# Mask rows rounded in the keys' second half, the first key half copied directly behind the key weights, and more clearings on GpSimd, in the opening of a fused attention kernel

## The chip, the cores and the metric

The kernel runs on one core of one Trainium2 chip. The metric is the device time in microseconds. Three runs of the kernel before gave 1230.65, 1237.00 and 1239.38 us, median 1237.0. The profile comes from one further execution, of 1231.46 us.

## The reference

A block on 16 samples of 112 tokens with 256 features, with a context of 375 tokens per sample. Cross attention with 16 heads of 16 features comes first; it has a scale `tau` per sample and an additive mask `delta` per key. Self attention with 8 heads of 128 features follows, in which values and outputs are mixtures of two of eight experts per head.

```python
x = x + xcond(layernorm(x), ctx, ctx, tau, delta, Wq, bq, Wk, bk, Wv, bv, Wo, bo)
x = x + ffn(layernorm(x), q_w, k_w, v_w, o_w, sel_v_w, sel_o_w, route_scale)

# xcond
q, k, v = split(query @ Wq.T + bq), split(key @ Wk.T + bk), split(value @ Wv.T + bv)
scores = einsum('bhqd,bhkd->bhqk', q, k) * tau + delta
p_attn = softmax(scores / sqrt(16))
return einsum('bhqk,bhkd->bhqd', p_attn, v) @ Wo.T + bo
```

## The kernel before

Three blocks run one after the other: `cross_block` (cross attention), `attend_block` (routing, values and self attention) and `output_block` (the output experts). Only `cross_block` is touched.

`cross_block` is written for the five engines separately. Each has a program of its own, and semaphores tie them together. Every engine walks through `step(b)` for b from -2 to 17, and each step has 12 units. In step b the engines work on the softmax of sample b, on the row maxima of sample b + 1 and on the projections of sample b + 2. Samples are loaded one further ahead. An instruction that waits holds back all that stands behind it on its engine, so the written order is the order of the work.

Keys and queries are kept in two parts, a high part (rounded) and a low part (the rest). `k_project(b, m)` computes key half m (128 features) in PSUM on TensorE. `k_high` (L390 to L394) rounds it to `kh[:, m]` on ScalarE, with the bias `bk` from the small loads. `k_low` (L500 to L503) puts the rest into `kl[:, m]` on VectorE. `x_transpose` turns the normalised input `xn`, `x_copy` (L384) copies it from PSUM to `xt` on ScalarE, and `q_project` reads that. `q_scaled` on VectorE adds the bias and multiplies by `tau4`; `q_high` on ScalarE and `q_low` on GpSimd split it.

The scores read stacked operands: `kst` holds 16 rows of the high part, 16 of the low part and 16 of the high part again for each half, then two mask rows; `qst` is its partner for the queries. SyncE copies the parts there by DMA: `stack_k(b, half)` issues four copies, for the first three samples after `fixed_rows(b)` with three more, and `stack_q(b)` issues six. The stacked buffers have gaps that have to be zero. The semaphores `zeros0` to `zeros2` count two clearings each, one of `kst` and one of `qst`. GpSimd clears buffers 1 and 2 (`clear`, L311), VectorE buffer 0. GpSimd also fills the value buffers `vf` with ones.

The mask makes a detour through DRAM (`dscr`). It is loaded as `d_in`, scaled by VectorE to `d_q` (L620), rounded by ScalarE to `d_hi` (L475), and its rest goes to `d_lo` on VectorE (L623). `d_hi` and `d_lo` have no storage of their own: they lie in the first 16 partitions of `kh[:, 0]` and `kl[:, 0]` (L162), the first key half. So the first key half of sample 0 may only be written once both have been read, which is what the waits on `d_out` (48, three writes) do on ScalarE (L477) and VectorE (L627). SyncE writes them (L252 to L257), and itself waits for `d_out` at L258 before its first step.

The weights `wk` and `wv` are rounded by `weight_rounded` (ScalarE) and their rest is taken by `weight_rest` (VectorE).

Of the kernel before, what the change touches and what calls it, by code (L numbers as in the profile page):

```python
# [16 lines left out]
F32 = mybir.dt.float32  # L17
# [5 lines left out]
B, S, D = 16, 112, 256  # L23
SK, KC = 375, 125
NC = SK // KC
SKP = SK + SK % 2
# [94 lines left out]
def cross_block(nc, t, dr):  # L121
# [5 lines left out]
    with ExitStack() as ctx:  # L127
# [34 lines left out]
        d_in, d_q, d_hi, d_lo = pf[0][0:B, 0:SKP], pf[1][0:B, 0:SKP], kh[0:B, 0], kl[0:B, 0]  # L162
# [22 lines left out]
        def has(b):  # L185
            return 0 <= b < B
# [86 lines left out]
        def _(pool):  # L273
# [10 lines left out]
            def q_low(b):  # L284
                pool.wait_ge(s["q_hi"], b + 1)
                if b:
                    pool.wait_ge(s["q_in"], 96 * b)
                g.tensor_tensor(ql[:], qf[:], qh[:].bitcast(F32), ALU.subtract).then_inc(s["q_lo"], 1)
# [22 lines left out]
            def clear(i):  # L311
                g.memset(kst[i][:].bitcast(F32), 0.0).then_inc(s[f"zeros{i}"], 1)
                g.memset(qst[i][:].bitcast(F32), 0.0).then_inc(s[f"zeros{i}"], 1)
# [8 lines left out]
            g.memset(vf[2][:], 1.0).then_inc(s["v_ones"], 1)  # L322
            q_low(0)
            clear(2)
# [20 lines left out]
        def _(act):  # L345
# [44 lines left out]
            def k_high(b, m):  # L390
                if b:
                    act.wait_ge(s[f"k_in{m}"], 64 * b)
                act.wait_ge(s["kp"], KD * b + m + 1)
                a.activation(kh[:, m], PS[:, 6, 0:SKP], ACT.Identity, bias=bk[:, m:m + 1]).then_inc(s["k_hi"], 1)  # L394
# [38 lines left out]
            def step(b):  # L433
                for u in range(UN):
# [7 lines left out]
                    if u == 0 and has(b + 2):  # L442
                        k_high(b + 2, 0)
                    if u == 1 and has(b + 1):
                        load_values(b + 1)
                    if u == 1 and has(b + 2):
                        x_copy(b + 2)
# [20 lines left out]
            def weight_rounded(n):  # L468
                act.wait_ge(s[n + "_in"], 16)
                a.copy(flat(w_hi[n]), flat(w_full[n])).then_inc(s["w_hi"], 1)  # L470

            c_high(0)
            weight_rounded("wk")
            act.wait_ge(s["d_q"], 1)
            a.copy(d_hi, d_q).then_inc(s["d_hi"], 1)  # L475
            weight_rounded("wv")
            act.wait_ge(s["d_out"], 48)  # L477
# [4 lines left out]
        def _(dve):  # L482
# [93 lines left out]
            def step(b):  # L576
                for u in range(UN):
                    if u == 0 and has(b):
                        max_low(b, 1)
                    if u == 0 and has(b + 2):  # L580
                        k_low(b + 2, 0)
# [36 lines left out]
            v.memset(qst[0][:].bitcast(F32), 0.0).then_inc(s["zeros0"], 1)  # L618
            dve.wait_ge(s["small_in"], 96)
            v.tensor_scalar(d_q, d_in, 0.25, None, ALU.mult).then_inc(s["d_q"], 1)  # L620
            v.tensor_scalar(tau4[:], tau4[:], 0.25, None, ALU.mult).then_inc(s["tau"], 1)
            dve.wait_ge(s["d_hi"], 1)
# [4 lines left out]
            dve.wait_ge(s["d_out"], 48)  # L627
# [1046 lines left out]
```

## Time and profile before

| what | us |
|---|---|
| runs, lowest, median, highest | 1230.65, 1237.0, 1239.38 |
| profiled execution | 1231.46 |
| its span, first to last instruction | 1229.6 |
| TensorE matmuls busy | 1110.4 |
| VectorE busy | 916.3 |
| ScalarE busy | 461.3 |
| GpSimd busy | 194.0 |

The span is what the profiler saw between the first and the last instruction; 1.9 us of the execution lie around it. Busy times add up what each engine did. An engine whose busy share is small can still set the pace in a stretch where the others wait for it. The timeline tells when each instruction started and how long it took; behind it stands in brackets the idle time before it, with what ended that. PE is TensorE, DVE is VectorE, ACT is ScalarE, POOL is GpSimd, and SPq and ACTq are the DMA issues of SyncE and ScalarE. The windows give the same busy times for a stretch, with the granted TensorE clock (1.00 is 2.4 GHz, 0.50 is 1.2 GHz) and the mean busy share of the 16 DMA engines.

### The profile page before, as it was taken

How to read it: one execution, taken by the hardware profiler on the slowest of the kernel's cores; microseconds unless marked ns; L12 is line 12 of the kernel's file. 1: busy time of each engine (PE TensorE's matmuls, PEld its weight loads, DVE VectorE, ACT ScalarE, POOL GpSimd, SP SyncE). 2: the span in 40 equal slices, each digit the busy share in tenths (PEclk: the TensorE clock that was granted, in tenths of full speed). 3: DMA queues.
4: the chain of work that ended last, by engine and by line, in shares of the span. 5: the costliest groups of instructions: out<-in, count | busy, mean ns of one | idle time of the engine just before them, and what ended most of it. 6: DMA issues, size and time to landing. Idle time of an engine off the chain costs nothing. (4 is left out here: it accounts for less than half of the span.)

```text
span 1229.6 us, 21925 instructions
## 1 busy us (share of the span) xinstructions
PE 1110.4 (90%) x7682; PEld 946.9 (77%) x7682; DVE 916.3 (75%) x2016; ACT 461.3 (38%) x1128; POOL 194.0 (16%) x177
## 2 busy tenths in 40 slices
PE   3788888888876999999999999989879999999998
PEld 2577676777765777888888889989867888888887
DVE  4576767677744789798688766666479889889997
ACT  2144444445442323322222223443543334334443
POOL 5132323232321300000000003433311000000000
PEclk9699999999986999999999999999989999999999
DMA  5778878777726111100100124548485775775753
GB/s 120 132 122 147 126 148 138 147 122 148 115 59 197 66 50 35 50 27 28 55 18 18 54 81 126 147 133 236 136 263 173 231 240 179 230 241 188 234 189 111
DMA packets 169911, 161.63 MB, mean 131 GB/s; under 512 B 61132, under 2 KB 162208, under 8 KB 169824
## 3 DMA queue, kind: packets, MB, share of 16 engines
q1 hardware_dynamic: 156976, 143.97, 45.7%
q10 hardware_dynamic: 12848, 16.53, 5.2%
q8 instruction: 52, 0.85, 0.3%
q14 instruction: 35, 0.29, 0.1%
HBM read 113.71 MB, written 22.53 MB: 111 GB/s over the span
## 5 line engine op out<-in xcount | busy, mean ns | idle before, releaser
L1547 PE MATMUL ps<-c_ow,c_wh 128*128 (+1 forms) x896 | 318.9, 401 | 12.4 <-DVE c_wl L1502 12.3
L1548 PE MATMUL ps<-c_ow,c_wl 128*128 (+1 forms) x896 | 252.3, 282 | 0.0
L1159 DVE SCALAR_TENSOR_TENSOR b_acc<-ps,b_gate,b_acc 128x128 f32<-128x128 f32 x672 | 184.6, 342 | 55.1 <-ACT b_acc L1044 54.1
L1547 PEld LDWEIGHTS ps<-c_ow,c_wh 128*128 128x128 f32 x896 | 170.4, 190 | 55.4 <-issue 11.2
L1486 ACT CAST c_wh<-ps 128x512 fp32r<-128x512 f32 x224 | 131.5, 588 | 192.0 <-DVE ps L1508 152.5
L1289 PE MATMUL ps<-v_hi,b_x2r 128*128 128x512 f32 x560 | 184.3, 400 | 2.6 <-DVE b_acc L1159 2.6
L1548 PEld LDWEIGHTS ps<-c_ow,c_wl 128*128 128x128 f32 x896 | 170.9, 191 | 0.0
L1502 DVE TENSOR_TENSOR c_wl<-ps,c_wh 128x512 fp32r<-128x512 f32 x224 | 153.7, 687 | 19.7 <-ACT c_wh L1486 11.0
L1044 ACT ACTIVATE b_acc<-ps,b_gate 128x128 f32<-128x128 f32 x224 | 80.8, 370 | 231.3 <-PE ps L1289 205.4
L1508 DVE TENSOR_TENSOR ps<-c_cx,c_gb 128x512 f32<-128x512 f32 x224 | 154.1, 711 | 17.9 <-DMA c_gb<-gscr 12.2
L569 DVE TENSOR_REDUCE a_nm<-ps 112x2 f32<-112x750 f32 x128 | 119.6, 935 | 62.2 <-PE ps L702 62.1
L431 ACT ACTIVATE a_pf<-ps 125x448 f32<-125x448 f32 x192 | 101.3, 548 | 83.3 <-PE ps L727 82.5
L1289 PEld LDWEIGHTS ps<-v_hi,b_x2r 128*128 128x128 f32 x560 | 106.4, 190 | 29.0 <-DVE b_acc L1159 3.5
L1289 PE MATMUL ps<-v_lo,b_x2r 128*128 128x512 f32 x280 | 111.5, 398 | 0.0
L1289 PE MATMUL ps<-b_late_hi,b_x2r 128*128 128x512 f32 x336 | 110.6, 396 | 0.0
L727 PE MATMUL ps<-a_qst,a_kst 128*125 128x224 f32 x384 | 84.8, 311 | 21.2 <-DMA a_qst<-a_mx 11.0
L981 POOL TENSOR_TENSOR b_att<-b_att,b_rden 112x896 f32<-112x896 f32 x16 | 26.9, 1684 | 407.1 <-DVE b_rden L1187 407.1
L702 PE MATMUL ps<-a_kst,a_qst 114*112 114x376 f32 x256 | 74.0, 372 | 17.1 <-DVE a_nm L569 14.9
L1306 PE MATMUL ps<-b_x2a,b_qk_hi 128*128 128x224 f32 x512 | 88.6, 277 | 0.0
L727 PEld LDWEIGHTS ps<-a_qst,a_kst 128*125 128x125 f32 x384 | 60.3, 193 | 33.6 <-ACT a_pf L431 28.9
L1306 PE MATMUL ps<-b_x2a,b_qk_lo 128*128 128x224 f32 x256 | 72.9, 285 | 8.5 <-DVE b_qk L1181 8.5
L1306 PEld LDWEIGHTS ps<-b_x2a,b_qk_hi 128*128 128x128 f32 x512 | 78.8, 194 | 0.0
(155 smaller groups left out, 1668.9 us busy)
## 6 DMA issues: line engine op xcount, KB each, us to landing
c_gb<-gscr SPq DMA_DIRECT2D x56, 1024.0 KB, 5.1
a_kst<-a_kh SPq DMA_DIRECT2D x64, 188.0 KB
c_ow_full<-in_ow SPq DMA_DIRECT2D x8, 1024.0 KB, 7.3
vscr<-b_acc SPq DMA_DIRECT2D x14, 512.0 KB, 2.6
b_vb<-vscr SPq DMA_DIRECT2D x16, 448.0 KB, 4.3
cscr<-b_cs SPq DMA_DIRECT2D x32, 224.0 KB, 2.5
c_cx<-cscr SPq DMA_DIRECT2D x7, 1024.0 KB, 5.8
a_kst<-a_kl SPq DMA_DIRECT2D x32, 188.0 KB
```

Of the source, the lines that this page charges most:

```text
L431: a.activation(pf[n % RING][:], PS[0:KC, 2 + n % 2, 0:4 * S], ACT.Exp).then_inc(s["p"], 1)
L569: v.tensor_reduce(nm[:, n, :, g % QUAD], PS[0:S, 0:2, 0:SK], AX.X, ALU.max, negate=True).then_inc(s["mx"], 1)
L727: m = mm(PS[0:KC, 2 + n % 2, j * 2 * S:(j + 1) * 2 * S], kst[b % 3][:, i, KC * c:KC * c + KC], qst[b % 3][:, i], start=True, stop=True)
L1044: a.activation(acc[i % 2][:, half, h], PS[:, bank(i, n), 0:P], ACT.Copy, scale=gate[:, H * (i - GROUPS[group(i)][0]) + h, e:e + 1]).then_i ...
L1159: v.scalar_tensor_tensor(out=acc[i % 2][:, half, h], in0=PS[:, bank(i, n), k * P:(k + 1) * P], scalar=gate[:, H * (i - GROUPS[group(i)][0] ...
L1289: m = mm(PS[:, bank(i, n)], x2r[:, i % X2_RING, l, k], expert_columns(r, k, h, half * 512), start=(c == 0), stop=(c == 5))
L1306: ins = mm(PS[:, m % 2, 2 * j * S:2 * (j + 1) * S], l[:, k, c], x2a[p % 2][:, r, k], start=(n == 0), stop=(n == 5))
L1486: a.copy(wh[q][:], w[q]).then_inc(s["w_hi"], 1)
L1502: v.tensor_tensor(wl[q][:], w[q], wh[q][:].bitcast(F32), ALU.subtract).then_inc(s["w_lo"], 1)
L1508: v.tensor_tensor(w[q], spread(cx[slot][:, h], 1, 2), gb[odd][:, 2 * q:2 * q + 2], ALU.mult).then_inc(s["w"], 1)
L1547: mm(PS[:, 4 + 2 * slot + i], wh[q][:, e, r], ow[:, he], start=(first and e == 0), stop=False, skip_group_check=True)
L1548: m = mm(PS[:, 4 + 2 * slot + i, 0:D], wl[q][:, e, r], ow[:, he, 0], start=False, stop=False, skip_group_check=True)
```

## The change

`d_hi` and `d_lo` now lie in `kh[0:B, 1]` and `kl[0:B, 1]`, the second key half. The wait for `d_out` is taken from ScalarE's and VectorE's openings. It stands in `k_high(0, 1)` alone now, so ahead of the second half's rounding for sample 0. `k_high(0, 0)` and `x_copy(0)` move on ScalarE ahead of the rounding of the mask, with a wait for the small loads before them (`bk` is needed). `k_low(0, 0)` moves on VectorE ahead of the low part of the mask. The clearing of `qst[0]` moves from VectorE to GpSimd, and `clear(2)` moves on GpSimd ahead of `q_low(0)`. SyncE's and TensorE's programs stay as they were.

```diff
--- before.py
+++ after.py
@@ -159,7 +159,7 @@
         mr = sb("mr", [4 * QUAD, S], F32R)
         mx = [sb(f"mx{n}", [4 * QUAD, S], F32R) for n in range(2)]
         pf = [sb(f"pf{i}", [KC, 4 * S]) for i in range(RING)]
-        d_in, d_q, d_hi, d_lo = pf[0][0:B, 0:SKP], pf[1][0:B, 0:SKP], kh[0:B, 0], kl[0:B, 0]
+        d_in, d_q, d_hi, d_lo = pf[0][0:B, 0:SKP], pf[1][0:B, 0:SKP], kh[0:B, 1], kl[0:B, 1]
         od = sb("od", [128, 4 * S])
         rs = sb("rs", [S, XH]); af = sb("af", [S, D])
         x2 = sb("x2", [S, D])
@@ -320,8 +320,9 @@
             inverse_root(0)
             g.memset(vf[1][:], 1.0).then_inc(s["v_ones"], 1)
             g.memset(vf[2][:], 1.0).then_inc(s["v_ones"], 1)
+            g.memset(qst[0][:].bitcast(F32), 0.0).then_inc(s["zeros0"], 1)
+            clear(2)
             q_low(0)
-            clear(2)
             c_low(1)
             inverse_root(1)
             q_low(1)
@@ -390,6 +391,8 @@
             def k_high(b, m):
                 if b:
                     act.wait_ge(s[f"k_in{m}"], 64 * b)
+                elif m:
+                    act.wait_ge(s["d_out"], 48)
                 act.wait_ge(s["kp"], KD * b + m + 1)
                 a.activation(kh[:, m], PS[:, 6, 0:SKP], ACT.Identity, bias=bk[:, m:m + 1]).then_inc(s["k_hi"], 1)
 
@@ -439,11 +442,11 @@
                     if u == 0 and has(b + 3):
                         load_ctx(b + 3)
                         load_x(b + 3)
-                    if u == 0 and has(b + 2):
+                    if u == 0 and has(b + 2) and b + 2 > 0:
                         k_high(b + 2, 0)
                     if u == 1 and has(b + 1):
                         load_values(b + 1)
-                    if u == 1 and has(b + 2):
+                    if u == 1 and has(b + 2) and b + 2 > 0:
                         x_copy(b + 2)
                     if u == 2 and has(b - 1):
                         load_residual(b - 1)
@@ -471,10 +474,12 @@
 
             c_high(0)
             weight_rounded("wk")
+            act.wait_ge(s["small_in"], 96)
+            k_high(0, 0)
+            x_copy(0)
             act.wait_ge(s["d_q"], 1)
             a.copy(d_hi, d_q).then_inc(s["d_hi"], 1)
             weight_rounded("wv")
-            act.wait_ge(s["d_out"], 48)
             for b in range(-2, B + 2):
                 step(b)
 
@@ -577,7 +582,7 @@
                 for u in range(UN):
                     if u == 0 and has(b):
                         max_low(b, 1)
-                    if u == 0 and has(b + 2):
+                    if u == 0 and has(b + 2) and b + 2 > 0:
                         k_low(b + 2, 0)
                     if u in S_AT and has(b + 1):
                         maximum(b + 1, S_AT.index(u))
@@ -615,16 +620,15 @@
             stats(0)
             weight_rest(0)
             norm(0)
-            v.memset(qst[0][:].bitcast(F32), 0.0).then_inc(s["zeros0"], 1)
             dve.wait_ge(s["small_in"], 96)
             v.tensor_scalar(d_q, d_in, 0.25, None, ALU.mult).then_inc(s["d_q"], 1)
             v.tensor_scalar(tau4[:], tau4[:], 0.25, None, ALU.mult).then_inc(s["tau"], 1)
+            k_low(0, 0)
             dve.wait_ge(s["d_hi"], 1)
             v.tensor_tensor(d_lo, d_q, d_hi.bitcast(F32), ALU.subtract).then_inc(s["d_lo"], 1)
             weight_rest(1)
             dve.wait_ge(s["tau"], 1)
             dve.wait_ge(s["keep"], 1)
-            dve.wait_ge(s["d_out"], 48)
             for b in range(-2, B + 2):
                 step(b)
```

VectorE, from the normalisation of the first input (`a_xn`) to the second key half. Before:

```order
L498 TENSOR_SCALAR a_xn<-a_xin,a_mv,a_rstd 112x256 [waits a_rstd]
L618 MEMSET a_qst 128x1792
L620 TENSOR_SCALAR a_pf<-a_pf 16x376 [waits a_small_in]
L621 TENSOR_SCALAR a_tau<-a_tau 128x16
L623 TENSOR_TENSOR a_kl<-a_pf,a_kh 16x376 [waits a_d_hi]
L610 TENSOR_TENSOR a_wv_lo<-a_wv_lo_full,a_wv_hi 128x512 [waits a_w_hi]
L502 SCALAR_TENSOR_TENSOR a_kl<-ps,a_bk,a_kh 128x376 [waits a_d_out,a_k_hi,a_keep,a_tau]
L519 TENSOR_SCALAR a_qf<-ps,a_bq,a_tau 128x112 [waits a_qp]
L519 TENSOR_SCALAR a_qf<-ps,a_bq,a_tau 128x112
L502 SCALAR_TENSOR_TENSOR a_kl<-ps,a_bk,a_kh 128x376 [waits a_k_hi]
```

and after:

```order
L503 TENSOR_SCALAR a_xn<-a_xin,a_mv,a_rstd 112x256 [waits a_rstd]
L624 TENSOR_SCALAR a_pf<-a_pf 16x376 [waits a_small_in]
L625 TENSOR_SCALAR a_tau<-a_tau 128x16
L507 SCALAR_TENSOR_TENSOR a_kl<-ps,a_bk,a_kh 128x376 [waits a_k_hi]
L628 TENSOR_TENSOR a_kl<-a_pf,a_kh 16x376 [waits a_d_hi]
L615 TENSOR_TENSOR a_wv_lo<-a_wv_lo_full,a_wv_hi 128x512 [waits a_w_hi]
L524 TENSOR_SCALAR a_qf<-ps,a_bq,a_tau 128x112 [waits a_qp,a_keep,a_tau]
L524 TENSOR_SCALAR a_qf<-ps,a_bq,a_tau 128x112
L507 SCALAR_TENSOR_TENSOR a_kl<-ps,a_bk,a_kh 128x376 [waits a_k_hi]
```

The clearing of `a_qst` is gone. The first key half's low part (`a_kl` from `ps`) has moved up three rows, in front of the mask's (`a_kl` from `a_pf`) and of the value weights' rest, and waits only for its high part.

ScalarE, from the rounding of the key weights to the second key half. Before:

```order
L470 CAST a_wk_hi<-a_wk_lo_full 128x512 [waits a_wk_in]
L475 CAST a_kh<-a_pf 16x376 [waits a_d_q]
L470 CAST a_wv_hi<-a_wv_lo_full 128x512 [waits a_wv_in]
L350 DMA a_cst<-in_ctxT 128x752 [waits a_c_lo,a_d_out]
L354 DMA a_xin<-in_x 112x256 [waits a_xn]
L394 ACTIVATE a_kh<-ps,a_bk 128x376 [waits a_kp]
L388 COPY a_xt<-ps 128x224 [waits a_xT]
L400 CAST a_qh<-a_qf 128x224 [waits a_qf]
L394 ACTIVATE a_kh<-ps,a_bk 128x376 [waits a_kp]
```

and after:

```order
L473 CAST a_wk_hi<-a_wk_lo_full 128x512 [waits a_wk_in]
L397 ACTIVATE a_kh<-ps,a_bk 128x376 [waits a_kp,a_small_in]
L389 COPY a_xt<-ps 128x224 [waits a_xT]
L481 CAST a_kh<-a_pf 16x376 [waits a_d_q]
L473 CAST a_wv_hi<-a_wv_lo_full 128x512 [waits a_wv_in]
L351 DMA a_cst<-in_ctxT 128x752 [waits a_c_lo]
L355 DMA a_xin<-in_x 112x256 [waits a_xn]
L403 CAST a_qh<-a_qf 128x224 [waits a_qf]
L397 ACTIVATE a_kh<-ps,a_bk 128x376 [waits a_kp,a_d_out]
```

The first key half (`a_kh` from `ps`) and the input copy (`a_xt`) moved from behind the two loads to directly behind the key weights. The wait `a_d_out` moved from the load of the next context to the second key half.

GpSimd, from the low part of the first context (`a_cl`) on. Before:

```order
L278 TENSOR_TENSOR a_cl<-a_cst,a_ch 128x752 [waits a_c_hi,a_consts]
L282 TENSOR_TENSOR a_rstd<-a_ve,a_half_pow 112x1 [waits a_ve]
L321 MEMSET a_vf 125x816
L322 MEMSET a_vf 125x816
L288 TENSOR_TENSOR a_ql<-a_qf,a_qh 128x224 [waits a_q_hi]
L312 MEMSET a_kst 128x3008
L313 MEMSET a_qst 128x1792
L278 TENSOR_TENSOR a_cl<-a_cst,a_ch 128x752 [waits a_c_hi]
```

and after:

```order
L278 TENSOR_TENSOR a_cl<-a_cst,a_ch 128x752 [waits a_c_hi,a_consts]
L282 TENSOR_TENSOR a_rstd<-a_ve,a_half_pow 112x1 [waits a_ve]
L321 MEMSET a_vf 125x816
L322 MEMSET a_vf 125x816
L323 MEMSET a_qst 128x1792
L312 MEMSET a_kst 128x3008
L313 MEMSET a_qst 128x1792
L288 TENSOR_TENSOR a_ql<-a_qf,a_qh 128x224 [waits a_q_hi]
L278 TENSOR_TENSOR a_cl<-a_cst,a_ch 128x752 [waits a_c_hi]
```

Behind the second and third value buffer (`a_vf`) three clearings follow without a wait between them; the low query part (`a_ql`) comes behind them, where it stood ahead of two.

## Rows read from the trace of the kernel before

**Rows 1.** page of the profile, section 1: busy us, share of the span, instructions

```profile
PE 1110.4 (90%) x7682; PEld 946.9 (77%) x7682; DVE 916.3 (75%) x2016; ACT 461.3 (38%) x1128; POOL 194.0 (16%) x177
```

**Rows 2.** timeline, GpSimd: start us, us, engine, line, operation [idle before]

```profile
9.58 0.78 POOL L321 MEMSET a_vf<- 125x816 f32 x1
10.30 0.78 POOL L322 MEMSET a_vf<- 125x816 f32 x1
...
22.45 2.60 POOL L312 MEMSET a_kst<- 128x3008 f32 x1
24.99 1.59 POOL L313 MEMSET a_qst<- 128x1792 f32 x1
```

**Rows 3.** timeline, VectorE, opening

```profile
9.67 1.55 DVE L498 TENSOR_SCALAR a_xn<-a_xin,a_mv,a_rstd 112x256 f32<-112x256 f32 x1 [0.46 <-POOL a_rstd L282]
...
13.86 0.54 DVE L623 TENSOR_TENSOR a_kl<-a_pf,a_kh 16x376 fp32r<-16x376 f32 x1 [0.49 <-ACT a_kh L475]
...
18.37 0.61 DVE L502 SCALAR_TENSOR_TENSOR a_kl<-ps,a_bk,a_kh 128x376 fp32r<-128x376 f32 x1 [3.29 <-ACT a_kh L394]
...
23.18 0.61 DVE L502 SCALAR_TENSOR_TENSOR a_kl<-ps,a_bk,a_kh 128x376 fp32r<-128x376 f32 x1 [1.82 <-ACT a_kh L394]
...
31.89 0.41 DVE L498 TENSOR_SCALAR a_xn<-a_xin,a_mv,a_rstd 112x256 f32<-112x256 f32 x1 [2.84 <-POOL a_rstd L282]
```

**Rows 4.** timeline, VectorE and GpSimd side by side in the second stage

```profile
396.48 4.61 POOL L976 TENSOR_TENSOR b_late_lo<-b_late_lo_full,b_late_hi 128x2048 fp32r<-128x2048 f32 x1 [8.96 <-ACT b_late_hi L1003]
396.56 4.67 DVE L1130 TENSOR_TENSOR b_eb<-b_ea,b_ex 128x128 f32<-128x128 f32 x1
```

**Rows 5.** timeline, ScalarE and its DMA issues (ACTq), opening

```profile
13.33 0.50 ACT L475 CAST a_kh<-a_pf 16x376 fp32r<-16x376 f32 x1 [6.65 <-DVE a_pf L620]
...
16.72 0.41 ACTq L350 DMA_DIRECT2D a_cst<-in_ctxT  x1
...
17.65 0.57 ACT L394 ACTIVATE a_kh<-ps,a_bk 128x376 fp32r<-128x376 f32 x1 [3.30 <-DMA dscr<-a_vf]
18.12 0.34 ACT L388 COPY a_xt<-ps 128x224 f32<-128x224 f32 x1
...
22.57 0.57 ACT L394 ACTIVATE a_kh<-ps,a_bk 128x376 fp32r<-128x376 f32 x1 [0.80 <-PE ps L640]
...
37.14 0.35 ACT L388 COPY a_xt<-ps 128x224 f32<-128x224 f32 x1 [2.83 <-PE ps L646]
```

**Rows 6.** timeline, TensorE matmuls, opening

```profile
11.31 0.59 PE L646 MATMUL ps<-ident,a_xn 112*128 112x112 f32 x2
18.61 2.02 PE L675 MATMUL ps<-a_xt,a_wq 128*128 128x112 f32 x8 [6.70 <-ACT a_xt L388]
...
22.02 0.52 PE L640 MATMUL ps<-a_ch,a_wk_hi 128*128 128x376 f32 x1
...
35.80 0.94 PE L702 MATMUL ps<-a_kst,a_qst 114*112 114x376 f32 x2 [2.15 <-DMA a_qst<-a_ql]
36.53 0.57 PE L646 MATMUL ps<-ident,a_xn 112*128 112x112 f32 x2
```

**Rows 7.** timeline, SyncE DMA issues, opening

```profile
14.49 0.33 SPq L254 DMA_DIRECT2D dscr<-a_kh  x1
...
19.04 0.26 SPq L208 DMA_DIRECT2D a_kst<-dscr  x1
...
22.02 0.45 SPq L204 DMA_DIRECT2D a_kst<-dscr  x1
23.81 0.55 SPq L202 DMA_DIRECT2D a_kst<-a_kh  x1
...
29.40 0.60 SPq L220 DMA_DIRECT2D a_qst<-a_ql  x1
```

**Rows 8.** windows: stretch, us, busy by engine (count), PEclk, DMA share, GB/s

```profile
22.00:33.00 11.00, 6.01 (x25) 5.04 (x25) 2.80 (x8) 1.39 (x2) 6.86 (x5) 0.90 1.15 130
...
41.00:50.00 9.00, 6.16 (x36) 4.52 (x34) 7.72 (x16) 1.73 (x4) 0.66 (x1) 1.00 0.50 77
```

## The prediction

> **What bounds the kernel now.** I read the page first: TensorE is busy 90% of the span and VectorE 75% [rows 1], so the kernel as a whole is limited by TensorE, and the change leaves every one of its matmuls in place. Only the opening can answer, so I went on with the timeline engine by engine over the first 36 us, then the windows.
>
> The opening is a chain of waits with mostly idle engines. TensorE transposes the normalised input at 11.31 and then stands until 18.61; its last product for the second key half starts at 22.02; the first scores start at 35.80, after 2.15 us of waiting for the last query copy [rows 6]. ScalarE holds the first key half and the input copy back until 17.65 and 18.12, because it first waits for the mask rows to land in DRAM (d_out) and issues two loads behind that wait, the first at 16.72 [rows 5]. SyncE writes the mask rows from 14.49, starts to build the stacked keys at 19.04, when the first key half's low part is there, runs dry at 22.02 + 0.45 = 22.47, goes on at 23.81 and issues the last query copy at 29.40 [rows 7]. From 22 to 33 us the DMA share is 1.15, so the copies behind those issues keep all engines full [rows 8]. After that each image passes through the same ring of waits between engines. Nothing there runs to a fixed date, so I take a shift of the first scores as a shift of the end.
>
> **The change, step by step.** It takes the wait for the mask rows out of the way of the first key half: the mask is rounded in the second half's storage. That alone would be a gain of about 3 us, worked out below. It also takes a clearing of 1792 columns from VectorE and puts three clearings on GpSimd directly behind the two that fill the value buffers. Their price is not GpSimd's own time. It is what stands beside them on VectorE.
>
> The normalisation of the first input takes 1.55 us at 9.67, and the same instruction takes 0.41 us at 31.89 [rows 3]. Under the long one run GpSimd's two fills, at 9.58 and at 10.30, the second ending at 10.30 + 0.78 = 11.08; the normalisation ends at 9.67 + 1.55 = 11.22, so 0.14 us after the second fill and not after the first [rows 2, 3]. I read that as VectorE being shut out while GpSimd clears, and not being let in where one fill follows the other without a wait. A second pair shows the same kind of block: a VectorE product that starts at 396.56 beside a GpSimd subtraction of 4.61 us takes 4.67 us [rows 4]. The low key parts, which read PSUM, aren't stretched beside clearings: 0.61 us at 23.18 under the one that started at 22.45, and the same 0.61 at 18.37 with GpSimd idle [rows 2, 3].
>
> In the changed program five fills and clearings run back to back. With 0.72 us from start to start of the fills, the third starts at 11.02; the clearing of 1792 columns takes 1.59 and that of 3008 columns 2.60, each overlapping the next by 0.06 (22.45 + 2.60 against 24.99) [rows 2]. So they end at 11.02 + 1.53 + 2.54 + 1.59 = 16.68. If VectorE is shut out for the whole row of them, the normalisation ends at 16.82 in place of 11.22. From there:
> - The transposes start 0.09 later and take 0.59 (11.31 against 11.22) [rows 3, 6]: until 17.50. The input copy starts 0.04 later and takes 0.34 (36.53 + 0.57 to 37.14, and the row at 18.12) [rows 5, 6]: 17.54 to 17.88.
> - The first key half needs only its product and is done long before. Its low part, 0.61 us, stands on VectorE behind two small scalings and ends before 17.9. It is hidden behind the transposes and the copy.
> - ScalarE takes its next instruction 0.10 before the last one ends (17.65 + 0.57 against 18.12), so it rounds the mask from 17.78; the low part follows 0.53 later (13.33 to 13.86), takes 0.54, and SyncE writes 0.09 behind (14.40 to 14.49) [rows 3, 5, 7]. The write starts at 17.78 + 0.53 + 0.54 + 0.09 = 18.94, against 14.49.
> - The gate opens 16.72 - 14.49 = 2.23 us after the first write starts [rows 5, 7]: at 21.2. SyncE now waits on this gate and not on the low key part, so its first stacking copy goes at 21.2 in place of 19.04: 2.2 us later.
> - The input projection starts 0.15 after the copy (18.12 + 0.34 to 18.61): 18.03. The second half's last matmul starts 3.41 later (22.02) and ends at 21.96 [rows 5, 6]. Its rounding needs that and the open gate (21.2), so it starts at 22.0 against 22.57, and its low part is 0.6 us earlier than at 23.18 [rows 3, 5]. TensorE's later value products and the next image's keys gain that 0.6 us, and then wait for the stack.
>
> The stack itself: by SyncE's issue times alone the gap before 23.81 closes, because the second half is ready when the first is issued, and the last copy goes at 21.2 + 3.43 + (29.40 - 23.81) = 30.2, 0.8 late. By the DMA engines, which are full from 22 us on, the whole 2.2 us stays. The bounds are +0.8 and +2.2; I take +2.0, near the second, because the share in that window is 1.15 [rows 8]. The clearings themselves cost nothing further: the third stacked buffer isn't needed until the third image, and the low query part on GpSimd comes at about 21, well after 16.7. The sum against the profiled execution, 1231.5 us, is 1233.5.
>
> That execution lies 5.5 us below the median of the three runs, 1237.0, and they reach from 1230.65 to 1239.38. By the median the sum would be 1239.0. I put the forecast in the middle of the two, at 1236.5.
>
> **Rivals.**
> - *The clearings hold nobody.* Then the 1.55 us has some other cause. Nothing in the rows speaks for one. Against it are the ends 0.14 and 0.06 us behind GpSimd's [rows 2 to 4]. The transposes take TensorE over from the key product at 11.31, so the first half can start at about 11.6. The other steps follow at the distances they have now: the input copy at 12.0, the low key part from 12.3 to 12.9 (17.65, 18.12 and 18.37 now), the mask's rounding at 12.3, the low mask until 13.4 [rows 3, 5, 6]. SyncE writes at 13.5, the gate opens at 15.7, and the stack starts 3.3 us early: 1228.2 on the profiled time. The full DMA engines keep the gain to that.
> - *One clearing at a time.* VectorE is shut out, but let in at each boundary. Then the normalisation would end soon after 10.36, the mask's scaling after the second fill, tau's scaling after the third clearing at 12.6 + 0.14, the low key part at 13.4, the low mask at 13.9. SyncE writes at 14.0, the gate opens at 16.2 and the stack starts 2.8 us early: 1228.7. Row 9.67 speaks against it, since one boundary was there and was not used [rows 2, 3]. The Trainium skill states this rule on the page SBUF — State Buffer, section "Who interferes with whom": the port pair that VectorE's two-port modes share with GpSimd is an exclusive lock held for one whole instruction. The trace agrees on the block, with 1.55 us against 0.41, and not on where it ends. The same section has a product of two SBUF inputs collide only with a GpSimd instruction that reads SBUF; the 4.67 us row is such a pair.
> - *A cold stretch more.* This one ends further on the slow side. The granted TensorE clock is 1.00 from 41 to 50 us, the 2.4 GHz level [rows 8]. The changed opening leaves TensorE idle longer before the first scores. If the low level, 1.2 GHz, also covered this stretch, its 6.16 us of matmul would double, and 9.00 - 6.16 = 2.84 us of idle would take some of it: +3.3, with the +2.2 above 1237.0. It decides for slower by over 1%, 12.4 us, only if about three such stretches were added.
> - *The shift is absorbed*: another wait already sets the first scores. The 2.15 us of waiting for a query copy [rows 6] speaks against that; 1231.5.
>
> **How the numbers follow.** Blocked for the whole row of clearings: 0.58. One clearing at a time: 0.15. Nobody held: 0.10. Cold stretch: 0.10. Absorbed: 0.07. A measurement of this kernel can tell about 1%, 12.4 us, from no change, and no case reaches that: they span -3.3 to +5.5 us. I leave 0.03 to each side for the spread of the runs. The range runs from the gains on the profiled time, 1228.2, to the cold stretch on the median, 1242.5; with a little less below and a little more above, it is 1229 to 1243.
>
> **What the changed profile would show.** The main step is right if the first normalisation lasts about 7 us (9.7 to 16.8), the mask rows are written at about 18.9, and the first stacking copy goes at about 21.2. It is wrong if the normalisation still ends at 11.2 or earlier. The DMA step is right if the first scores start about 2 us later than 35.8, and wrong if only the issue gap moves. The cold stretch is right if the granted clock is low after 41 us. If the normalisation is long and the first scores are still not later, then something other than the stack sets them. If the times differ by more than 6 us, the cause lies outside the opening, and this argument doesn't have it.

## The result and the profile after

| | before | changed |
|---|---|---|
| median of the runs, us | 1238.19 (8 runs) | 1250.18 (8 runs) |
| lowest and highest | 1230.65, 1243.12 | 1237.00, 1253.87 |
| span of the profiled execution | 1229.6 | 1248.1 |

The ratio is 1.0071, with a 95% interval of 1.0038 to 1.0104, so the change made the kernel slower by 0.4 to 1.0%, some 9 us; the two medians of the table lie 12 us apart. A later comparison gave 1.0078 (1.0052 to 1.0104). The forecast was 1236.5 us with a range of 1229 to 1243, from +2 us in the opening. The median of 1250.18 lies outside the range.

The timeline of the changed kernel, VectorE, answers to [rows 3]:

```profile
9.81 7.17 DVE L503 TENSOR_SCALAR a_xn<-a_xin,a_mv,a_rstd 112x256 f32<-112x256 f32 x1 [2.18 <-POOL a_rstd L282]
...
18.48 0.54 DVE L628 TENSOR_TENSOR a_kl<-a_pf,a_kh 16x376 fp32r<-16x376 f32 x1 [0.65 <-ACT a_kh L481]
...
22.83 0.61 DVE L507 SCALAR_TENSOR_TENSOR a_kl<-ps,a_bk,a_kh 128x376 fp32r<-128x376 f32 x1 [1.77 <-ACT a_kh L397]
```

The normalisation lasts 7.17 us. Beside it, GpSimd's timeline, which answers to [rows 2]:

```profile
9.73 0.77 POOL L321 MEMSET a_vf<- 125x816 f32 x1
10.45 0.77 POOL L322 MEMSET a_vf<- 125x816 f32 x1
11.17 1.58 POOL L323 MEMSET a_qst<- 128x1792 f32 x1
12.71 2.60 POOL L312 MEMSET a_kst<- 128x3008 f32 x1
15.25 1.58 POOL L313 MEMSET a_qst<- 128x1792 f32 x1
```

Five fills and clearings follow one another, and the last ends at 15.25 + 1.58 = 16.83. The normalisation ends at 16.98, 0.15 later. It passed four boundaries between fills without getting in. SyncE's issues, which answer to [rows 7]:

```profile
19.11 0.33 SPq L254 DMA_DIRECT2D dscr<-a_kh  x1
...
22.05 0.26 SPq L208 DMA_DIRECT2D a_kst<-dscr  x1
...
31.16 0.60 SPq L220 DMA_DIRECT2D a_qst<-a_ql  x1
34.64 0.25 SPq L208 DMA_DIRECT2D a_kst<-dscr  x1
```

ScalarE's issues and TensorE's first scores, which answer to [rows 5, 6]:

```profile
31.03 0.35 ACTq L351 DMA_DIRECT2D a_cst<-in_ctxT  x1
...
33.42 0.68 ACTq L377 DMA_DIRECT2D v_lo_full<-in_vw  x1
```

```profile
32.78 0.52 PE L644 MATMUL ps<-a_ch,a_wk_hi 128*128 128x376 f32 x1
40.21 0.94 PE L706 MATMUL ps<-a_kst,a_qst 114*112 114x376 f32 x2 [6.91 <-DMA a_qst<-a_ql]
```

The first scores wait 6.91 us for a query copy and start at 40.21, 9.05 us after the last query copy's issue at 31.16. In the kernel before that distance was 35.80 - 29.40 = 6.40 us [rows 6, 7]. The windows of the changed kernel, which answer to [rows 8]:

```profile
22.00:33.00 11.00, 5.95 (x25) 5.15 (x24) 2.81 (x8) 1.39 (x2) 2.50 (x3) 0.89 0.88 111
33.00:41.00 8.00, 1.09 (x4) 0.72 (x4) 0.61 (x1) 0.57 (x1) 0.00 (x0) 0.50 1.14 187
41.00:50.00 9.00, 7.18 (x28) 6.03 (x27) 5.42 (x11) 1.28 (x3) 0.66 (x1) 0.63 0.34 43
```

From 33 to 41 us the DMA share is 1.14 and TensorE works 1.09 of 8 us. Over 41 to 50 us its granted clock is 0.63, where it was 1.00.

### The profile page after: what moved, and what is told of

It is laid out like the page before. It is cut to its first block and busy times, and to the rows that moved or that the text cites. A ratio compares the mean times of both kernels' runs of the same rounds, so it can differ in the third digit from the quotient of the medians.

```text
span 1248.1 us, 21925 instructions
## 1 busy us (share of the span) xinstructions
PE 1121.3 (90%) x7682; PEld 955.5 (77%) x7682; DVE 919.7 (74%) x2015; ACT 461.2 (37%) x1128; POOL 195.6 (16%) x178
## 5 line engine op out<-in xcount | busy, mean ns | idle before, releaser
L1551 PEld LDWEIGHTS ps<-c_ow,c_wh 128*128 128x128 f32 x896 | 170.0, 190 | 55.9 <-issue 11.5
```

Of the source, the lines that this page charges most:

```text
L1551: mm(PS[:, 4 + 2 * slot + i], wh[q][:, e, r], ow[:, he], start=(first and e == 0), stop=False, skip_group_check=True)
```

## The experiments

Each comparison is with the kernel before on the same chip. First the changed kernel and its clearings.

**Clearings put back, new order kept.**

```diff
             g.memset(vf[2][:], 1.0).then_inc(s["v_ones"], 1)
-            g.memset(qst[0][:].bitcast(F32), 0.0).then_inc(s["zeros0"], 1)
-            clear(2)
             q_low(0)
+            clear(2)
...
             norm(0)
+            v.memset(qst[0][:].bitcast(F32), 0.0).then_inc(s["zeros0"], 1)
```

> The changed kernel with its clearings put back where they stood before: buffer 0 of the stacked queries is cleared by VectorE behind the first normalisation, and the two clearings of buffer 2 stand on GpSimd behind the first low query part. The mask's storage and the new order on ScalarE and VectorE stay. Theory (the clearings shut VectorE out): the first normalisation lasts 1.55 us again and ends at 11.2, the mask rows are written at about 14.6, the first stacking copy goes at about 16.9 against 19.0 before, the first scores start near 33.7 against 35.8, and the whole is 2 us faster than before. Rival (the new order itself is what costs): the first scores start later than 35.8 and the whole is as slow as the changed kernel, about 9 us over before.

Ratio 1.0005 (0.9984 to 1.0026). VectorE and TensorE in its timeline:

```profile
9.66 1.55 DVE L502 TENSOR_SCALAR a_xn<-a_xin,a_mv,a_rstd 112x256 f32<-112x256 f32 x1 [0.45 <-POOL a_rstd L282]
```

```profile
36.35 0.94 PE L706 MATMUL ps<-a_kst,a_qst 114*112 114x376 f32 x2 [8.16 <-DMA a_qst<-a_ql]
```

```profile
17.32 0.26 SPq L208 DMA_DIRECT2D a_kst<-dscr  x1
...
26.42 0.60 SPq L220 DMA_DIRECT2D a_qst<-a_ql  x1
```

The normalisation is short again and the first stacking copy went at 17.32, 1.7 us earlier than before. But the first scores came at 36.35, not at 33.7. The last query copy was issued at 26.42, so the stack took 9.93 us from there. Both theories missed, though the rival had the later first scores right: the order brings a gain at the stack's start, and something takes it away before its end.

**Clearings moved, old order.** The same edit the other way round, in the kernel before.

> The kernel before with the clearings alone moved: buffer 0 of the stacked queries and both of buffer 2 are cleared by GpSimd directly behind the value fills. Mask storage and order stay as before. Theory (shut out): the normalisation lasts about 7.1 us, the mask rows are written at about 18.2, the first key half waits for them, the first stacking copy goes at about 22.8 and the second key half follows late, so the first scores start at 40 or later and the whole is slower than before by 5 us or more, no better than the changed kernel. Rival (the order costs, the clearings don't): normalisation 1.55 us, first scores at 35.8, no difference to before.

Ratio 1.0027 (1.0007 to 1.0047).

```profile
9.76 7.16 DVE L499 TENSOR_SCALAR a_xn<-a_xin,a_mv,a_rstd 112x256 f32<-112x256 f32 x1 [2.18 <-POOL a_rstd L282]
```

```profile
39.58 0.94 PE L702 MATMUL ps<-a_kst,a_qst 114*112 114x376 f32 x2 [2.06 <-DMA a_qst<-a_ql]
```

```profile
33.28 0.60 SPq L220 DMA_DIRECT2D a_qst<-a_ql  x1
```

The clearings alone stretch the normalisation to 7.16 us in the old order as well. The first scores are 3.8 us late, and the whole is 3.3 us slower, less than the 5 us expected and better than the changed kernel. Here the stack took 39.58 - 33.28 = 6.30 us from its last issue, as before. By the ratios the new order alone costs 0.6 us (interval -2.0 to +3.2) and the clearings alone 3.3 (0.9 to 5.8), while both together cost about 9. So by these estimates the two parts don't add up; together they cost more.

**The changed kernel again.**

> The changed kernel once more, unedited, on the same chip as the others, for its time beside theirs and for a second trace. Theory (chain only): the first scores start at 40.2 again and the whole is 4.4 us slower than before. Rival (clock): the loss beyond the 4.4 us of the opening lies in stretches at the low TensorE clock and differs from execution to execution; the ratio comes out between 1.003 and 1.011, and the second trace has its low stretches at other places or another number of them.

Ratio 1.0078 (1.0052 to 1.0104).

```profile
29.71 0.35 ACTq L351 DMA_DIRECT2D a_cst<-in_ctxT  x1
...
32.10 0.68 ACTq L377 DMA_DIRECT2D v_lo_full<-in_vw  x1
```

```profile
31.10 0.60 SPq L220 DMA_DIRECT2D a_qst<-a_ql  x1
33.33 0.25 SPq L208 DMA_DIRECT2D a_kst<-dscr  x1
```

```profile
43.57 0.94 PE L706 MATMUL ps<-a_kst,a_qst 114*112 114x376 f32 x2 [11.58 <-DMA a_kst<-dscr]
```

The same program started its first scores at 43.57, 3.4 us later than in the first trace. Its loads were issued 1.3 us earlier (the value weights at 32.10, against 33.42), and the second sample's stack with them (33.33, against 34.64). The last query copy had the same time in both. So within this program the stack lands the later, the sooner that traffic follows it. The theory's 40.2 missed. The ratio lies in the range that the clock rival gave, but so it would with any other loss of this size.

The 1.3 us come from TensorE's value products for the first sample, which the rounding of the next context, and through it the loads, wait for. Here is one of them in the first trace and one in the second:

```profile
24.14 0.41 PE L644 MATMUL ps<-a_wv_hi,a_ch 128*125 128x256 f32 x1
```

```profile
23.84 0.28 PE L644 MATMUL ps<-a_wv_hi,a_ch 128*125 128x256 f32 x1
```

The first twelve follow one another at 0.21 us there and at 0.12 here, and the rounding starts at 28.33 and at 27.02. Why TensorE ran them at one pace or the other isn't shown: the windows give a granted clock of 1.00 from 23.4 to 26 us in both.

**Clearings behind the scaling of tau.**

```diff
+            pool.wait_ge(s["tau"], 1)
+            g.memset(qst[0][:].bitcast(F32), 0.0).then_inc(s["zeros0"], 1)
             g.memset(vf[1][:], 1.0).then_inc(s["v_ones"], 1)
             g.memset(vf[2][:], 1.0).then_inc(s["v_ones"], 1)
-            g.memset(qst[0][:].bitcast(F32), 0.0).then_inc(s["zeros0"], 1)
-            clear(2)
             q_low(0)
+            clear(2)
```

> The changed kernel with GpSimd's fills and clearings held back until VectorE has scaled the mask and tau: a wait on tau's scaling, then the clearing of buffer 0, the two fills, the low query part, and last the clearings of buffer 2. Theory (shut out): the normalisation lasts 0.4 us and ends at about 10.1, the mask rows are written at about 13.5, the first stacking copy goes at about 15.8, the first scores start near 32.5, and the whole is 3 us faster than before and about 12 us faster than the changed kernel. Rival (the order costs): no faster than before.

Ratio 1.0023 (0.9994 to 1.0052).

```profile
9.65 0.41 DVE L504 TENSOR_SCALAR a_xn<-a_xin,a_mv,a_rstd 112x256 f32<-112x256 f32 x1 [0.45 <-POOL a_rstd L282]
```

```profile
34.46 0.94 PE L707 MATMUL ps<-a_kst,a_qst 114*112 114x376 f32 x2 [6.80 <-DMA a_qst<-a_ql]
```

The normalisation takes 0.41 us and the mask rows are written at 13.47, as expected, so the block on VectorE is shown from both sides. The first scores came at 34.46 and not at 32.5, 9.06 us from the last issue (25.40), as in the changed kernel's first trace. The whole, expected 3 us faster than before, isn't faster.

The next four hold back the traffic that follows the first stack.

**The changed kernel with this traffic held.**

```diff
-                    if u == 0 and has(b + 3):
+                    if u == 0 and has(b + 3) and b != -1:
                         load_ctx(b + 3)
                         load_x(b + 3)
...
-                    if u == 1 and has(b + 1):
+                    if u == 1 and has(b + 1) and b != -1:
                         load_values(b + 1)
...
                         x_copy(b + 2)
+                    if u == 1 and b == -1:
+                        load_ctx(2)
+                        load_x(2)
+                        load_values(0)
...
                 sp.wait_ge(s["k_lo"], 2 * b + half + 1)
+                if b == 1 and half == 0:
+                    sp.wait_ge(s["q_in"], 96)
+                    sp.wait_ge(s["k_in0"], 64)
+                    sp.wait_ge(s["k_in1"], 64)
```

> The changed kernel with the traffic behind the first stack held back: ScalarE issues the loads of the third context, the third input and the first value weights behind the copy of the second input, and SyncE starts the second sample's stacked keys only when the first sample's stack has landed. Theory (collision: those transfers share the DMA engines with the rest of the first stack): normalisation still 7.2 us and first stacking copy still at 22.0, but the first scores start 6.4 us after the last query copy's issue at 31.2, as in the kernel before, so near 37.5 and not at 40.2 to 43.6; the whole is 2 to 4 us faster than the changed kernel. Rival (the back-to-back issue of the stack itself makes it land late): first scores at 40 or later again.

Ratio 1.0029 (1.0001 to 1.0057).

```profile
30.93 0.60 SPq L224 DMA_DIRECT2D a_qst<-a_ql  x1
```

```profile
37.92 0.94 PE L714 MATMUL ps<-a_kst,a_qst 114*112 114x376 f32 x2 [6.05 <-DMA a_qst<-a_ql]
```

The normalisation is as long as ever (7.17 us), but the first scores come at 37.92, 6.99 us after the last issue. That is the +2 us of the forecast at the first scores, and the collision is shown: the rival, by which the stack's own back-to-back issue makes it late, expected 40 or more. By the ratios the loss is some 5 us smaller than in the changed kernel, though the two intervals overlap.

**Only the three loads held**, with the first three hunks alone.

> The changed kernel with the three loads alone issued behind the copy of the second input; the second sample's stacked keys go as they are ready. One look. Theory (collision): the first scores start between 37.5 and 40.2; how far of the way tells whether the loads or the second stack do the harm. Rival: no change, 40.2 or later.

A single run: 1241.2 us, first scores at 39.55, 8.63 us after the last issue (30.92). Its value products ran at the slower pace, so its neighbour is the changed kernel's first trace with 9.05. Against that the loads give back 0.4 us. The larger part, down to 6.99, is the second sample's stack, as far as one trace can tell.

**The kernel before with both holds.**

> The kernel before with the same two holds. Theory (collision): in the kernel before these transfers come 1.4 us and more behind the last query copy, so holding them gives little: first scores 0 to 1.5 us earlier than 35.8, the whole within 1.5 us of before. Rival (the holds themselves cost or gain by something else): a difference of 2 us or more.

Ratio 1.0023 (0.9997 to 1.0049); first scores at 35.19, against 35.80. The kernel before has little to gain there. The estimate for the whole, +2.8 us, lies on the rival's side, but its interval includes no difference. The hold may not be free: it sends the next samples' transfers later. The first rounding of the second norm's result (`x2_high` of sample 0) started at 105.57, against 102.75 to 104.29 in three traces of the kernel before.

**Clearings behind tau, and both holds.**

> The kernel of the clearings held behind the scaling of tau, with the traffic behind the first stack held back in the same way. Theory (shut out, and collision): last query copy issued at 25.4, first scores 6.3 us later, near 31.8 against 34.5 without the hold and 35.8 before; the whole is 3 to 4 us faster than before. Rival (collision is not it): first scores at 34.5, the whole no faster than before. Rival (clock): first scores early, but the low TensorE clock starts earlier and lasts longer and gives the gain back, so the whole is within 2 us of before.

Ratio 1.0007 (0.9982 to 1.0031); first scores at 32.35.

```profile
32.35 0.94 PE L715 MATMUL ps<-a_kst,a_qst 114*112 114x376 f32 x2 [5.88 <-DMA a_qst<-a_ql]
```

That is 3.45 us earlier than before, the earliest of all variants, and the whole isn't measurably faster, where 3 to 4 us had been expected. The clock rival's number fits, within 2 us of before, but this run doesn't show its reason. No variant beats the kernel before.

**Fillers against the low clock.** These three ask whether the low level gives the opening's gain back. The calls of `fill` stand at the places that each text names.

```diff
+            def fill(n):
+                for _ in range(n):
+                    mm(PS[:, 7, 0:D], w_hi["wk"][:, 0, 0:128], w_hi["wk"][:, 0], start=True, stop=True)
```

> The kernel with GpSimd's clearings behind tau and the traffic held, plus 64 filler matmuls of 256 columns (two copies of the rounded key weights into an unused PSUM bank; they compute nothing that is read) in TensorE's three idle places of the opening: 18 ahead of the second sample's first key half, 28 ahead of the first scores, 18 ahead of the first transposed scores. Theory (clock: the opening's gain is given back because TensorE's low level covers more of the work behind the first scores): the granted clock stays at 1.00 over most of 24 to 55 us instead of 0.50, the step behind the first scores is 2 us and more shorter, and the whole is 4 to 7 us faster than before. Rival (the low level isn't what gives the gain back): clock up, whole within 1 us of 1.0007 times before.

Ratio 1.0043 (1.0011 to 1.0074).

```profile
22.00:33.00 11.00, 9.41 (x62) 9.18 (x61) 1.44 (x3) 1.40 (x2) 2.32 (x2) 1.00 0.85 94
33.00:41.00 8.00, 5.84 (x36) 4.50 (x34) 6.32 (x13) 1.20 (x3) 0.66 (x1) 1.00 0.93 166
41.00:50.00 9.00, 5.05 (x34) 4.08 (x33) 5.62 (x9) 1.06 (x2) 2.32 (x2) 1.00 1.00 126
```

> The kernel before with 46 filler matmuls at the same places (18, 10 and 18; they compute nothing that is read). Theory (clock): the two low stretches at 30.9 and 51.4 us shrink or vanish, first scores still near 35.8, and the whole is 2 to 4 us faster than before; then the difference to the filled kernel of the early opening is the 3.4 us by which the first scores are earlier there. Rival: no difference to before.

Ratio 1.0042 (1.0011 to 1.0072).

```profile
29.45 0.60 SPq L220 DMA_DIRECT2D a_qst<-a_ql  x1
```

```profile
31.64 0.68 ACTq L376 DMA_DIRECT2D v_lo_full<-in_vw  x1
```

```profile
35.83 0.71 PE L702 MATMUL ps<-a_kst,a_qst 114*112 114x376 f32 x2 [3.12 <-DMA a_qst<-a_ql]
```

> The changed kernel with 68 filler matmuls at the same places (18, 32 and 18; they compute nothing that is read), nothing held. Theory (shut out, collision and clock add up): first scores at 40 to 43 again, but the low stretch behind them gone, so the whole is 2 to 4 us faster than the changed kernel and still 4 to 6 us slower than before. Rival (clock costs nothing): as slow as the changed kernel, 9 us over before.

Ratio 1.0112 (1.0052 to 1.0172); first scores at 43.72.

```profile
41.00:50.00 9.00, 5.62 (x21) 5.18 (x22) 2.88 (x4) 0.35 (x1) 0.00 (x0) 0.51 0.33 40
```

In the first of these kernels the fillers did what they were for: the granted clock is 1.00 in all three windows. Without them the same opening had this:

```profile
22.00:33.00 11.00, 2.89 (x8) 2.42 (x9) 1.02 (x2) 0.90 (x2) 2.28 (x2) 0.56 0.85 93
33.00:41.00 8.00, 6.45 (x23) 5.46 (x22) 4.28 (x6) 1.28 (x3) 0.66 (x1) 0.54 0.93 155
41.00:50.00 9.00, 4.98 (x27) 3.52 (x27) 6.83 (x15) 1.06 (x2) 2.27 (x2) 0.84 0.90 134
```

So the granted clock of 0.56 from 22 to 33 us became 1.00. And none of the three is measurably faster than its kernel without them, where gains of 2 to 7 us had been expected. That doesn't give the low clock's price. Fillers add work of their own, which no run prices alone. They also hurry TensorE's key products, and with them the traffic: in the filled changed kernel the value weights' load went at 31.20, against 32.01 to 33.42 in the four traces without fillers, and the first scores were late again. There the low stretch behind them stayed, at 0.51, so this run doesn't test what its absence is worth.

The filled kernel before has another lesson. Its value weights' load comes 2.19 us behind the last query copy, as close as in the changed kernel's first trace (2.26), and yet the first scores start 6.38 us after that copy, as in the kernel before. The distance from the last copy's issue can't be what decides.

**More traces of both kernels.**

> The kernel before once more, one look, for a second trace. What is asked: which of the milestones repeat. Theory (only the opening is systematic): first scores at 35.2 to 36.5 and the first x2 rounding at 102.7 to 103.5 again, while the samples' loop and the attention stage behind it differ by some us from the first trace, with low clock stretches at other places. Rival (loop and attention are fixed by the kernel): every milestone within 0.5 us of the first trace.

> The kernel before, third trace. Expected as for the second: first scores at 35.2 to 36.5, first x2 rounding at 102.7 to 103.5, the later stages differing between traces by some us (theory), or every milestone within 0.5 us (rival).

> The changed kernel, third trace. Theory (opening): first scores between 40.2 and 43.6 again, 5 to 8 us behind before, and the first x2 rounding 7 to 8 us behind; the rest of the run differs from before by no fixed amount. Rival (the samples' loop is slower too): again four or more of its eleven even periods at 21.9 to 22.1 us instead of 20.6, where before has one.

> The changed kernel, fourth trace. Expected as for the third: first scores between 40.2 and 43.6 and first x2 rounding 7 to 8 us behind before (theory), or again four or more long periods in the samples' loop (rival).

With the earlier traces there are three of the kernel before and four of the changed one. All times are in us; the second stage is dated by GpSimd's first `b_rank` memset, and the last column is the span less that.

| trace | span | value weights' load | first scores | `x2_high` of sample 0 | second stage | rest |
|---|---|---|---|---|---|---|
| before, first | 1229.6 | 33.76 | 35.80 | 102.75 | 387.2 | 842.4 |
| before, second | 1234.9 | 32.60 | 35.85 | 104.29 | 387.3 | 847.6 |
| before, third | 1232.1 | 32.51 | 35.71 | 104.24 | 387.5 | 844.6 |
| changed, first | 1248.1 | 33.42 | 40.21 | 109.87 | 398.5 | 849.6 |
| changed, second | 1240.6 | 32.10 | 43.57 | 110.98 | 393.6 | 847.0 |
| changed, third | 1245.4 | 32.01 | 43.41 | 111.56 | 396.4 | 849.0 |
| changed, fourth | 1236.0 | 33.27 | 40.10 | 108.50 | 391.4 | 844.6 |

The third trace's row beside the fourth's, TensorE in the changed kernel:

```profile
43.41 0.94 PE L706 MATMUL ps<-a_kst,a_qst 114*112 114x376 f32 x2 [11.52 <-DMA a_kst<-dscr]
```

```profile
40.10 0.94 PE L706 MATMUL ps<-a_kst,a_qst 114*112 114x376 f32 x2 [6.96 <-DMA a_qst<-a_ql]
```

The first scores take one of two times in the changed kernel, 40.1 to 40.2 or 43.4 to 43.6, and which one goes with the date of the loads: about 33.3 or about 32.1. It goes with the pace of the value products as well: 0.41 us each in the first and fourth trace, 0.28 in the second and third. In the kernel before, the loads have two dates too (33.8 and about 32.6, with the same two paces), and the scores don't answer (35.7 to 35.9). By means, the changed kernel is 6.0 us late at the first scores (41.8 against 35.8), 6.5 at `x2_high` (110.2 against 103.8) and 7.6 at the second stage (395.0 against 387.3). The rest differs by 2.7 us (847.6 against 844.9), while it varies by 5 us within either kernel. The expected dates of `x2_high` were missed: 104.2 and 104.3 in the kernel before, not 102.7 to 103.5, and 6.5 us between the kernels, not 7 to 8. The rival of a loop that is slower by itself falls. Of its eleven even periods the changed kernel had five long ones, of 21.9 to 22.1 us, in the first trace, but two, one and one in the others; the kernel before had one, two and one.

## Why the prediction missed

**The block on VectorE** held, with its size: 7.17 us for the normalisation where 7.15 (9.67 to 16.82) was forecast, four boundaries passed over, 7.16 in the old order, 0.41 with the clearings moved away. The two rivals that let VectorE in fall. One reading behind it was off without harm: the subtraction pair ends at 401.09 and 401.23, so 0.14 us apart and not 0.06 [rows 4]. The rule of the Trainium skill (SBUF — State Buffer, "Who interferes with whom") is right on who blocks whom. On one instruction as the length of the lock, the 7.17 us decide against it for fills that follow one another without a wait. Whether the lock is held on or taken again by the next fill, no run tells.

**The mask rows** were written at 19.11 (forecast 18.94). *The gate* was put 2.23 us behind the write, at 21.2; the stacking copy went at 22.05, 2.94 behind. That term was 0.7 too small. The distance is 2.74 to 2.98 in every trace in which the second context's load is issued ahead of the write, and 2.23 where it comes after the gate's opening (20.60, clearings moved alone; 16.72 before). That this load is the cause was not tried by itself. The 2.23 are also dated by another engine: ScalarE's load marks them, and SyncE's first stacking copy marks the others. So part of the 0.7 may be SyncE's own step from the gate to its copy.

**The stack's landing is the step that failed.** The prediction said "By the DMA engines, which are full from 22 us on, the whole 2.2 us stays" and took +2.0 with +2.2 as the upper bound. It measured +4.4 and +7.8. The bound was none, because it moved the stack alone against a fixed background. The change moves the two apart. The stack waits for the mask rows and starts 3 us later, while what comes after the second key half (third context, value weights, second sample's stack) waits for something else and comes slightly earlier: 33.42 and 34.64, where the last query copy had been issued at 31.16. So 2.3 and 3.5 us lie between where there were 4.4 and 5.6 [rows 7]. The rows for the kernel before are these, ScalarE's issue of the value weights and SyncE's of the second sample's stack:

```profile
33.76 0.68 ACTq L376 DMA_DIRECT2D v_lo_full<-in_vw  x1
```

```profile
34.98 0.25 SPq L208 DMA_DIRECT2D a_kst<-dscr  x1
```

With that traffic held the first scores fall to 37.92. Counted from its first copy the stack then takes 16.10 us (from 21.82), and 16.15 in the kernel before with the same holds (19.04 to 35.19). So for the stack alone the shift of its start does pass on whole, as the prediction had it. What it left out is the traffic behind.

How close that traffic comes has to be counted from the stack's first copy. By this distance all traces with nothing held fall in order, and by the distance from the last copy the filled kernel before does not:

| traces | last query copy to value weights | to first scores | first stacking copy to value weights | to first scores |
|---|---|---|---|---|
| before (three) | 3.1 to 4.4 | 6.3 to 6.4 | 13.5 to 14.7 | 16.7 to 16.8 |
| clearings moved, old order | 4.4 | 6.3 | 14.7 | 16.7 |
| before, filled | 2.2 | 6.4 | 12.5 | 16.7 |
| clearings behind tau | 2.4 | 9.1 | 11.5 | 18.2 |
| changed, first and fourth | 2.2 to 2.3 | 9.1 | 11.3 to 11.4 | 18.2 |
| clearings put back, new order | 1.9 | 9.9 | 11.0 | 19.0 |
| changed, second and third | 1.0 | 12.4 to 12.5 | 10.1 | 21.5 to 21.6 |
| changed, filled | 0.2 | 12.7 | 9.3 | 21.9 |

That copies of the stack still wait for the DMA engines when its last one is issued would explain this; it is argued and not shown. On the collision itself the Trainium skill says in general (DMA: Bandwidth & Descriptors, "Issuing engines are not separate DMA queues"): transfers issued by different engines run on the same 16 DMA engines and interleave. The runs here bear it out, with 3.4 us more where the traffic came 1.3 us sooner.

**The shift stays to the end**: 6.0 us at the first scores became 7.6 at the second stage and about 9 in the time. By these means the step held roughly for this sign. The prediction had said that a difference above 6 us would have its cause outside the opening; yet 6.0 of the 9 us or so are there at the first scores. Within the changed kernel the step is weaker: of the 3.4 us between its two openings 2.1 are left at `x2_high`, and by means of two traces each none at the second stage, where these traces differ by up to 7 us. For a gain it did not hold: 3.45 us earlier first scores brought nothing measurable. The hold's own cost, 2.8 us by the ratio of the kernel before with both holds (interval -0.4 to +6.1), may be where it went; that isn't settled.

**The cold stretch** happened in part: the low level lasted beyond 41 us in all four changed traces. Over 41 to 50 us the granted clock was 0.63, 0.52, 0.51 and 0.67 there, against 1.00, 0.89 and 0.89 in the three traces of the kernel before. Whether it cost the 3.3 us that it was priced at stays open. The only filled kernel whose clock was 1.00 there had another opening, and in the filled changed kernel the stretch stayed low.

**The forecast of no measurable change** rested on 1% as the limit. The loss is 0.7%, so inside it, but it was clear of the noise in both comparisons, with eight and with six runs of the changed kernel, and the time lay beyond the range.

## What to carry to other kernels

Moving work to an idle engine has a price on its neighbour: look for a VectorE instruction that gets longer beside GpSimd, and count all GpSimd instructions that follow one another without a wait as one block. When a change moves a burst of DMA copies, list what is issued in the 10 us behind it and whether that moves too. Count the distance from the burst's first copy, and trust bounds from the full engines of the old trace only if this distance stays. And when one execution of a kernel differs from another by several us, compare milestones over several traces before a stretch is blamed.

## What was not expected

Which of VectorE and GpSimd is blocked can turn with a few hundredths of a microsecond. In the first trace of the kernel before, GpSimd's first context subtraction took 1.77 us from 6.90, and the key weights' rest on VectorE was blocked for 2.11 us from 7.10:

```profile
6.90 1.77 POOL L278 TENSOR_TENSOR a_cl<-a_cst,a_ch 128x752 fp32r<-128x752 f32 x1
```

```profile
7.10 2.11 DVE L610 TENSOR_TENSOR a_wk_lo<-a_wk_lo_full,a_wk_hi 128x512 fp32r<-128x512 f32 x1
```

In the changed kernel's first trace VectorE started at 6.96, 0.06 behind GpSimd, took 0.68, and it was GpSimd that got longer:

```profile
6.90 2.37 POOL L278 TENSOR_TENSOR a_cl<-a_cst,a_ch 128x752 fp32r<-128x752 f32 x1
```

```profile
6.96 0.68 DVE L615 TENSOR_TENSOR a_wk_lo<-a_wk_lo_full,a_wk_hi 128x512 fp32r<-128x512 f32 x1
```

It isn't a difference between the two kernels: both show both orders. In the second trace of the kernel before VectorE started 0.03 behind and got in (0.68 us), and in the changed kernel's fourth it started 0.09 behind and was blocked (2.22 us).

A second surprise is that one program has two openings. The pace of twelve value products moves the loads behind the first stack by 1.3 us, and that decides on 3.4 us of the first scores once the distance is short.
